# Two-layer graph attention on one core: pulls of edges in 5 runs, and where the list scatters are issued

## What was changed

The pulls become five: one of 512 edges and four of 32 edges for each window, each an indirect DMA with one index a window into a table of rows of 8 edges. They go ahead of all scatters. The chunks are ranked one tile sooner, the first two before tile 0, and their slots are made after the scores of a tile and not before them. All 392 scatters are issued in the first block; layer 0 has none, and the kept columns `slot_late` and `pay_late` go.

```diff
@@ -65,16 +65,17 @@
 CW = EPAD // CHUNKS
 CB = BLK // CHUNKS
 PAD_NODE = 4095
-PULL = 16
-PULLS = CAP // PULL
-PULL_ROWS = EPAD // PULL + 80
+PULL = 8
+TAIL_ROWS = 2 * CAP // PULL
+PULL_ROWS = EPAD // PULL + TAIL_ROWS
+
+
+RUNS = 4
+RUN = P // RUNS
 
 
 FAR = 8191
 NOWHERE = 127
-
-
-LATE = 19
 
 assert TILES == G * GT and EP * ER == E and ER % 2 == 0
 assert EJ * EQ == BLK and CHUNKS * CB == BLK and EPAD >= E
...
@@ -317,7 +313,7 @@
 
         def chunks_of(i):
 
-            return [c for c in range(CHUNKS) if c * (TILES - 2) // CHUNKS == i]
+            return [c for c in range(CHUNKS) if c * (TILES - 1) // CHUNKS - 1 == i]
 
         @block.sync
         def _(sp):
...
@@ -419,20 +415,17 @@
                         bounds_check=last_slot, oob_is_err=False).then_inc(scattered, 16)
 
             pool.wait_ge(empty_out, 16)
-            for i in range(TILES):
-                if i == PULL_STEP:
-                    pool.wait_ge(pull_ready, 1)
-                    pool.wait_ge(pack_out, 16 * (EJ + 1))
-                if PULL_STEP <= i < PULL_STEP + 4:
-                    for j in range((i - PULL_STEP) * PULLS // 4, (i - PULL_STEP + 1) * PULLS // 4):
-                        pool.indirect_dma_start(
-                            out=pulled[:, j * PULL:(j + 1) * PULL], out_offset=None, in_=pack_d,
-                            in_offset=bass.IndirectOffsetOnAxis(ap=pull_idx[:, j:j + 1], axis=0),
-                            bounds_check=last_pull, oob_is_err=False).then_inc(pulled_in, 16)
-                for c in chunks_of(i - 2):
-                    if c < LATE:
-                        scatter(c)
-            pool.wait_ge(scattered, 16 * LATE * CB)
+            pool.wait_ge(pull_ready, 1)
+            pool.wait_ge(pack_out, 16 * (EJ + 1))
+            for j in range(1 + RUNS):
+                cols = slice(OWN * P + (j - 1) * RUN, OWN * P + j * RUN) if j else slice(0, OWN * P)
+                pool.indirect_dma_start(
+                    out=pulled[:, cols], out_offset=None, in_=pack_d,
+                    in_offset=bass.IndirectOffsetOnAxis(ap=pull_idx[:, j:j + 1], axis=0),
+                    bounds_check=last_pull, oob_is_err=False).then_inc(pulled_in, 16)
+            for c in range(CHUNKS):
+                scatter(c)
+            pool.wait_ge(scattered, 16 * BLK)
 
         @block.scalar
...
@@ -555,7 +548,7 @@
                     transpose_h(i + 1, 1)
                 multiply(i, 1)
                 if i == LIST_STEP + 1:
-                    turn_lists(1 + max(c for n in range(i - 1) for c in chunks_of(n)))
+                    turn_lists(1 + max(c for n in range(-1, i - 1) for c in chunks_of(n)))
                 for c in chunks_of(i - 1):
                     add_ranks(c)
             pe.wait_ge(va_scored, 2 * KC)
...
@@ -685,11 +677,10 @@
             def slot_chunk(c):
                 cols = slice(c * CB, (c + 1) * CB)
                 dve.wait_ge(ranked, c + 1)
-                to = slot_T[:, cols] if c < LATE else slot_late[:, (c - LATE) * CB:(c - LATE + 1) * CB]
                 then(dve.tensor_tensor(turned_rank[:, :], aux[c % 2][:, 0:CB], way[:, cols], ALU.mult), slot_math)
                 then(dve.tensor_scalar(over[:, :], aux[c % 2][:, 0:CB], CAP + 0.5, 1.0e6, ALU.is_gt, ALU.mult), slot_math)
                 then(dve.tensor_tensor(over[:, :], over[:, :], turned_rank[:, :], ALU.add), slot_math)
-                then(dve.tensor_tensor(to, over[:, :], slot0[:, cols], ALU.add), slots_done)
+                then(dve.tensor_tensor(slot_T[:, cols], over[:, :], slot0[:, cols], ALU.add), slots_done)
 
             def score_w1(k):
...
@@ -709,9 +700,11 @@
             then(dve.tensor_scalar(odd_i[:, :], wid_i[:, :], 1, None, ALU.bitwise_and), consts)
             then(dve.tensor_copy(shift[:, :], odd_i[:, :]), consts)
             then(dve.tensor_copy(back[:, :], back_i[:, :]), consts)
-            then(dve.tensor_copy(order[:, :], iota[:, 0:PULLS]), consts)
-            then(dve.scalar_tensor_tensor(out=order[:, OWN_PULLS:PULLS], in0=back[:, :], scalar=shift[:, :],
-                                          in1=iota[:, OWN_PULLS:PULLS], op0=ALU.mult, op1=ALU.add), consts)
+            then(dve.memset(order[:, 0:1], 0.0), consts)
+            then(dve.tensor_scalar(order[:, 1:1 + RUNS], iota[:, 0:RUNS], float(STEP), float(OWN * P // PULL),
+                                   ALU.mult, ALU.add), consts)
+            then(dve.scalar_tensor_tensor(out=order[:, 1:1 + RUNS], in0=back[:, :], scalar=shift[:, :],
+                                          in1=order[:, 1:1 + RUNS], op0=ALU.mult, op1=ALU.add), consts)
             then(dve.tensor_scalar(shift[:, :], shift[:, :], float(WIN), None, ALU.mult), consts)
             then(dve.tensor_scalar(node0[:, :], wid[:, :], float(WIN), None, ALU.mult), consts)
...
@@ -720,26 +713,26 @@
             statistics(1)
             first_rows()
             slot_bases()
+            for c in chunks_of(-1):
+                rank_chunk(c)
             dve.wait_ge(weights_in, 16 * (KC + 2))
             for i in range(TILES):
                 if i + 2 < TILES:
                     statistics(i + 2)
                 for c in chunks_of(i):
                     rank_chunk(c)
-                for c in chunks_of(i - 2):
-                    slot_chunk(c)
                 if i == LIST_STEP:
                     list_by_dst()
                 if VA_STEP <= i and i - VA_STEP < KC:
                     score_w1(i - VA_STEP)
                 score(i)
+                for c in chunks_of(i - 1):
+                    slot_chunk(c)
             merge_shared()
-            dve.wait_ge(late_kept, 1)
 
 
 def attend(nc, x, bias, va_d, loc_d, list_d, table0, table1, x1_d, al_d, ident,
-           idx0, idx0_last, idx0_first, idx0_last_first, loc0, loc0_last, a_src, a_dst, iota, nid,
-           slot_late, pay_late):
+           idx0, idx0_last, idx0_first, idx0_last_first, loc0, loc0_last, a_src, a_dst, iota, nid):
     RING = 2 * RC
     with ExitStack() as ctx:
...
@@ -940,13 +931,6 @@
                         out=ring[:, t % 2, blocks(c), :][:, q, :], out_offset=None, in_=table0,
                         in_offset=bass.IndirectOffsetOnAxis(ap=idx, axis=0),
                         bounds_check=last_row, oob_is_err=False).then_inc(gathered[r % RING], 16)
-                late = BLK - LATE * CB
-                for b in range(r * late // (TILES * RC), (r + 1) * late // (TILES * RC)):
-                    pool.indirect_dma_start(
-                        out=list_d, out_offset=bass.IndirectOffsetOnAxis(ap=slot_late[:, b:b + 1], axis=0),
-                        in_=pay_late[:, b:b + 1], in_offset=None,
-                        bounds_check=last_slot, oob_is_err=False).then_inc(scattered, 16)
-            pool.wait_ge(scattered, 16 * (CHUNKS - LATE) * CB)
 
         @block.scalar
         def _(act):
```

More of the change, by code:

```diff
@@ L147, in build @@
                 a_dst = sb0("a_dst", [P, TILES, H])
-                slot_late = sb0("slot_late", [P, BLK - LATE * CB], U32)
-                pay_late = sb0("pay_late", [P, BLK - LATE * CB])
                 lists_and_project(nc, x, src, dst, w0, att_src, att_dst, w1, a1, pack_d, last_d, win_d, va_d, loc_d,
                                   list_d, table0, ident, found, found_last, shift, idx0, idx0_last, idx0_first,
-                                  idx0_last_first, loc0, loc0_last, a_src, a_dst, iota, nid, slot_late, pay_late)
+                                  idx0_last_first, loc0, loc0_last, a_src, a_dst, iota, nid)
                 attend(nc, x, bias, va_d, loc_d, list_d, table0, table1, x1_d, al_d, ident,
-                       idx0, idx0_last, idx0_first, idx0_last_first, loc0, loc0_last, a_src, a_dst, iota, nid,
-                       slot_late, pay_late)
+                       idx0, idx0_last, idx0_first, idx0_last_first, loc0, loc0_last, a_src, a_dst, iota, nid)
             idx1 = sb("idx1", [P, RC, NWP], U32)
@@ L165, in lists_and_project @@
                       table0, ident, found, found_last, shift, idx0, idx0_last, idx0_first, idx0_last_first, loc0,
-                      loc0_last, a_src, a_dst, iota, nid, slot_late, pay_late):
+                      loc0_last, a_src, a_dst, iota, nid):
     LEN = EJ * P
     AHEAD = 3
-    PULL_STEP = 1
     LIST_STEP = 6
     VA_STEP = 17
-    OWN_PULLS = OWN * P // PULL
+    STEP = RUN // PULL
     with ExitStack() as ctx:
@@ L199, in lists_and_project @@
         pack = sb("pack", [EQ, LEN], I32)
-        tail_pack = sb("tail_pack", [80, PULL], I32)
+        tail_pack = sb("tail_pack", [TAIL_ROWS // 2, 2 * PULL], I32)
         part_i = [sb(f"part_i{k}", [EQ, LEN], I32) for k in range(3)]
@@ L213, in lists_and_project @@
         first = sb("first", [NWP, 1])
-        pull_f = sb("pull_f", [NWP, PULLS])
-        pull_idx = sb("pull_idx", [NWP, PULLS], U32)
+        pull_f = sb("pull_f", [NWP, 1 + RUNS])
+        pull_idx = sb("pull_idx", [NWP, 1 + RUNS], U32)
         pulled = sb("pulled", [NWP, CAP], I32)
```

(18 more changed lines are left out.)

## What the kernel has to compute

```python
h = jnp.maximum(_layernorm(x, axis=-1), 0.0)
x = x + L0(h, ...)
h = jnp.maximum(_layernorm(x, axis=-1), 0.0)
x = x + L1(h, ...)

def L0(x, edge_index, W, att_src, att_dst, bias):      # slope 0.2, H = 4, C = 256
    xp = (x @ W).reshape(N, H, C)
    a_src = jnp.einsum('nhc,hc->nh', xp, att_src)
    a_dst = jnp.einsum('nhc,hc->nh', xp, att_dst)
    e = jax.nn.leaky_relu(a_src[src] + a_dst[dst], 0.2)          # with self loops
    m = jax.ops.segment_max(e, dst, num_segments=N)
    ee = jnp.exp(e - m[dst])
    alpha = ee / jax.ops.segment_sum(ee, dst, num_segments=N)[dst]
    out = jax.ops.segment_sum(xp[src] * alpha[:, :, None], dst, num_segments=N)
    return jax.nn.relu(out.reshape(N, H * C) + bias)

def L1(x, W, a, src, dst):                              # slope 0.1
    h = x @ W
    e = jnp.exp(-jax.nn.leaky_relu((h @ a_l)[src] + (h @ a_r)[dst], negative_slope=0.1))
    rowsum = jax.ops.segment_sum(e, src, num_segments=N)
    return jax.nn.elu(jax.ops.segment_sum(e[:, None] * h[dst], src, num_segments=N) / (rowsum[:, None] + 1e-5))
```

## Where the time went without the edit

| what | value |
|---|---|
| time, median of 3 (lowest to highest) | 2037.07 us (2032.43 to 2041.15) |
| profiled execution: its own time, its span | 2034.4 us, 2032.8 us |
| mean granted clock of TensorE | 0.839 of full |
| busy: PE, DVE, ACT, POOL | 1642.2, 1138.2, 400.8, 1384.3 us |
| DMA | 560.54 MB, mean 276 GB/s |

### One profiled run, no edit

How to read it: one execution, slowest core, us unless ns; L and a number is a source line. 1 busy time by engine, 2 the same in 40 slices (tenths; PEclk the granted TensorE clock), 3 DMA queues, 4 the chain that set the end, 5 groups by cost and what they waited for, 6 DMA issues and landing times. The chain is left out here.

```text
span 2032.8 us, 27674 instructions
## 1 busy us (share of the span) xinstructions
PE 1642.2 (81%) x10226; PEld 913.0 (45%) x10226; DVE 1138.2 (56%) x2763; ACT 400.8 (20%) x791; POOL 1384.3 (68%) x1331
## 2 busy tenths in 40 slices
PE   5885898796487678787877878824899999999995
PEld 2442444342244445454444545511455555555554
DVE  4885777876256666666666666752333344433341
ACT  2121122111011212112121221211222222222221
POOL 2477777773777777777777777307677777777730
PEclk9997999898577787777777767666899999999997
DMA  6331233321999999999999999429999999999951
GB/s 216 103 93 41 86 92 105 101 77 63 376 305 336 333 332 356 338 333 349 328 343 338 339 349 339 163 83 411 395 404 407 403 409 407 400 403 408 407 213 47
DMA packets 187999, 560.54 MB, mean 276 GB/s; under 512 B 46439, under 2 KB 51252, under 8 KB 187604
## 3 DMA queue, kind: packets, MB, share of 16 engines
q0 software_dynamic: 140832, 416.41, 56.1%
q1 hardware_dynamic: 43428, 129.15, 19.0%
q10 hardware_dynamic: 3600, 13.16, 1.6%
HBM read 553.70 MB, written 53.27 MB: 299 GB/s over the span
## 5 line engine op out<-in xcount | busy, mean ns | idle before, releaser
L939 POOL DMA_INDIRECT ring<-layer_rows,idx x360 | 387.5, 1076 | 122.2 <-issue 106.8
L1505 POOL DMA_INDIRECT ring<-layer_rows,idx x360 | 364.2, 1012 | 118.4 <-issue 107.9
L515 PE MATMUL mm<-w_sb,hT 128*128 128x512 f32 x800 | 368.9, 616 | 0.0
L416 POOL DMA_INDIRECT src_lists<-pay_T,slot_T x266 | 280.7, 1055 | 103.1 <-issue 83.5
L1071 PE MATMUL acc<-ring,weight 128*32 128x256 f32 (+1 forms) x3600 | 324.8, 484 | 7.2 <-DVE weight L1178 7.2
L515 PEld LDWEIGHTS mm<-w_sb,hT 128*128 128x128 f32 x800 | 155.4, 200 | 179.0 <-issue 179.0
L1567 PE MATMUL acc<-ring,weight 128*32 128x512 f32 x1600 | 200.7, 621 | 35.4 <-ACT weight L1515 35.4
L1071 PEld LDWEIGHTS acc<-ring,weight 128*32 128x32 f32 (+1 forms) x3600 | 148.0, 137 | 126.1 <-issue 84.1
L1022 PE MATMUL turned<-ident,edge_a 128*16 128x128 f32 (+1 forms) x125 | 39.3, 315 | 186.2 <-ACT score_T L964 146.6
L1143 DVE TENSOR_REDUCE highest<-wide 128x4 f32<-128x512 f32 x125 | 86.1, 689 | 174.4 <-PE wide L1038 172.3
L1600 PE MATMUL mm_l<-w_high,hT_high 128*128 128x512 f32 x400 | 167.6, 419 | 1.8 <-DVE y L1675 1.8
(11 more groups left out here) (234 smaller groups left out, 2279.5 us busy)
## 6 DMA issues: line engine op xcount, KB each, us to landing
layer_rows<-row_l ACTq DMA_DIRECT2D x25, 514.0 KB, 3.7
layer_rows<-row_l SPq DMA_DIRECT2D x25, 514.0 KB, 7.3
own<-layer_rows SPq DMA_DIRECT2D x25, 512.0 KB
x<-xb SPq DMA_DIRECT2D x25, 512.0 KB
x1t<-x SPq DMA_DIRECT2D x25, 512.0 KB, 8.8
xt<-in_x_dram SPq DMA_DIRECT2D x24, 512.0 KB
xb<-in_x_dram SPq DMA_DIRECT2D x24, 512.0 KB, 12.3
out_dram<-y SPq DMA_DIRECT2D x24, 512.0 KB
```

Of the source, the lines that this page charges most:

```text
L416: pool.indirect_dma_start(out=list_d, out_offset=bass.IndirectOffsetOnAxis(ap=slot_T[:, b:b + 1], axis=0), in_=pay_T[:, b:b + 1], in_offse ...
L515: last = pe.matmul(mm[k][:, f * HALF:(f + 1) * HALF], hT[k][:, c, :], w_sb[:, c, f * HALF:(f + 1) * HALF], start=c == 0, stop=c == KC - 1)
L939: pool.indirect_dma_start(out=ring[:, t % 2, blocks(c), :][:, q, :], out_offset=None, in_=table0, in_offset=bass.IndirectOffsetOnAxis(ap=i ...
L1505: pool.indirect_dma_start(out=fetched(t, c)[:, q, :], out_offset=None, in_=table1, in_offset=bass.IndirectOffsetOnAxis(ap=idx, axis=0), bo ...
```

## Measured

Slower: a run takes 3.4% more time than it did.

| what | before | after |
|---|---|---|
| time, median | 2035.83 us (10 runs) | 2102.49 us (9 runs, 2098.14 to 2114.95) |
| ratio to before, 95% interval | | 1.0342 [1.0315, 1.0369] |
| span of the profiled execution | 2032.8 us | 2100.6 us |
| first block, to the first gather of layer 0 | 505.8 us | 622.7 us |
| layer 0, from there to the first gather of layer 1 | 861.7 us | 816.5 us |

The change costs 3.4%, where a gain was forecast. The blocks add up to the difference of the spans: +116.9 - 45.2 - 3.9 = +67.8 us.

What follows compares the result with a forecast made beforehand. GpSimd's issue of indirect DMAs was taken to set layer 0's gather stretch, not the first stage. From 2037 us, 96 us later start and 115 us back in layer 0 made 2018 us, range 1972 to 2056 us.

Steps and rivals of the forecast that it cites:

- GpSimd's rate: On GpSimd, each scatter was to take 1.37 us, so 392 in a row in the first stage take 537 us.
- The first block: All 392 scatters on GpSimd, the first at about 60 us, were to start layer 0's gathers 96 us later.
- VectorE's wait for the pulled lists: In the first stage, VectorE was to get the lists before tile 6, so this wait goes; no separate size given.
- the step that failed: In layer 0, without 126 scatters, a tile was to take 27.0 us instead of 31.6, giving 115 us back.
- TensorE's need: In layer 0, TensorE was said to need about 24.6 us a tile, being busy seven to eight tenths.
- The way to the other side: TensorE's low clock and landing waits hold layer 0 at 28.7 us a tile: 73 us back, 2060 us; no own chance.

## Looking back

### Why the prediction was wrong

**The main cause.** The 126 scatters were moved out of layer 0, where GpSimd's time is one limit of three that lie close together, to the end of the first block, where GpSimd had 13.7 us free and beyond that alone sets when the block ends. There they cost 152.5 us. With them in layer 0, and the new pulls and ranks kept, GpSimd's last scatter of the block went at 447.2 us, the block ended with the other engines, and the first gather of layer 0 went at 470.2 us; with all 392 in the first block GpSimd issued until 614.4 us, the last 144 us of it while no other engine had an instruction, and the first gather went at 622.7 us. Layer 0 gave back only 45 us for them. With the scatters put back in layer 0 the kernel took 1994.48 us, 1.9% less than the kernel before; with them moved it took 2102.49 us.

**GpSimd's rate: right on average.** 1.37 us a scatter was forecast, and 392 of them took (613.38 - 70.72) / 391 = 1.388 us each. The pace was not one steady rate, though: 1.42 us each up to 470 us, and 1.30 us from there to 614 us, while nothing else ran. By the Trainium skill, page "DMA: Bandwidth & Descriptors", section "SWDGE vs HWDGE vs iDMA", the descriptors of a DMA issued from GpSimd are computed in software on that engine. The trace fits with that: it books each indirect DMA as about 1 us of GpSimd's own busy time.

**The first block: right in kind, short in size.** All 392 scatters on GpSimd's line were to start layer 0 96 us later, and it started 116.9 us later. The first scatter was to go at 60 us and went at 70.7 us, which is 10.7 of the 21 us: the slots of the first chunks stand behind the ranks of chunk 2 and the scores of tile 0. The rate gave about 7 us and the end of the block 3 us. The forecast also said that VectorE's wait for the pulled lists would go. In the kernel before it was 18.5 us, and it went, but behind GpSimd's line of scatters that was worth nothing; with the 126 scatters left in layer 0, the pulls and ranks started layer 0 at 470.2 us and not at 505.8.

**Layer 0: the step that failed.** The forecast took the 404 GB/s of layer 1 for the rate that layer 0's 10.8 MB a tile could reach, got 26.7 us a tile for the DMA, took 27.0, and so 115 us back. In the changed kernel layer 0 moved 357 GB/s at a DMA share (the mean busy share of the core's 16 DMA engines) of 1.00, and took 29.65 us a tile from gather to gather, and 45 us came back to the first gather of layer 1. Here lie 70 us of the error. The trace of the kernel before had the warning, in its windows of layer 0 (the last three figures are TensorE's granted clock, the DMA share and GB/s):

```profile
800.00:900.00 100.00, 80.40 (x669) 49.05 (x661) 64.46 (x152) 20.59 (x50) 77.34 (x72) 0.73 0.99 342
900.00:1000.00 100.00, 75.44 (x645) 45.42 (x643) 64.06 (x152) 19.08 (x48) 78.04 (x73) 0.75 1.00 340
1000.00:1100.00 100.00, 78.99 (x681) 47.38 (x680) 66.80 (x162) 19.18 (x49) 76.06 (x72) 0.74 0.99 337
```

The share was 0.98 to 1.01 from 600 to 1200 us: the DMA engines were full at 338 GB/s while GpSimd was full as well, and the rate was taken for GpSimd's doing alone. That DMA traffic holds the changed kernel's layer 0 was shown twice. With 91.7 MB of gathered rows not fetched the time from first to last gather fell from 741.3 to 691.6 us. With `places`, four loads a tile that SyncE issues, cut from 640 columns to 8, it fell to 695.1 us. Rows gathered in even order brought nothing (750.8 us). The Trainium skill, page "Trainium Kernel Development and Optimization", section "Key Constraints", says that DMAs issued from the SyncE, ScalarE and GpSimd queues run on the same 16 DMA engines and interleave. The trace agrees: 0.32 MB a tile less in SyncE's loads sped up GpSimd's gathers by 46 us.

**TensorE's need: too low as well, by all that shows.** The forecast gave it 24.6 us a tile, which was its busy time before the change, 78% of a tile, at a mean clock of about 0.74. With the 91.7 MB not fetched a tile took 27.7 us, with TensorE busy 92.6% at a clock of 0.73 to 0.79 and the DMA share at 0.80 to 0.85. That TensorE set this tile is read from these shares; no run tested it. If it did, an estimate of what a free DMA would have given back is 25 x (31.6 - 27.7), some 98 us, still less than the first block's 117 us.

**The way to the other side: the right stretch, another limit.** The forecast's strongest way to a slower kernel was layer 0 held at 28.7 us a tile by TensorE's low clock and waits on landings, and 2060 us. Layer 0 was the stretch that fell short, but DMA held it, at 29.65 us, and the first block was longer besides: 2018 + 21 + 70 - 4 = 2105 us, where the last term is layer 1 and 2102.49 us was measured.

### What to carry to other kernels

Before work is moved off the engine that bounds a stage, find the stage's second and third limit at the rates that this stage shows, and not a neighbour's: GpSimd stood at 31.6, DMA at 29.65 and TensorE, as far as can be read, at 27.7 us a tile, so that 7 us of issues a tile were worth 2. Where the work goes, count its full price beyond the slack. Here GpSimd's last scatter of the first block went at 613.4 us and not at 447.2, 166.2 us for 126 scatters; from it to the first gather of layer 0 it was 9.3 us and not 23.0, so that 13.7 us had been free, and the rest is the 152.5 us paid. And time the parts of a change apart: here the pulls and ranks alone were worth 41 us.

### What the runs showed of the hardware

TensorE's granted clock followed its work. With 39% of layer 0's adding matmuls left out, the clock's mean over stretches of 100 us fell from between 0.73 and 0.78 to between 0.59 and 0.70, the mean adding matmul took 558 ns and not 491, and both TensorE's busy time and layer 0 stayed as they were; a busy share without the clock beside it says little of the room that TensorE has. The Trainium skill, page "TensorE: Matmul & The Clock Gate", Part 1, says that a monitor of the array's activity sets what share of the clock's pulses passes, and that the throttled state is the default. The trace agrees, with 0.50 granted in the 144 us without a matmul.

A DMA share of 0.98 to 1.02 stood beside 338, 357 and 370 GB/s in three versions of layer 0 (the kernel before, the changed one, and the one with `places` cut to 8 columns), and one of 1.03 beside 406 GB/s in layer 1. The share says that the DMA engines are full, not how much they move. What beyond the `places` loads keeps layer 0's rate below layer 1's stays open.

An indirect DMA's price on GpSimd depended on what ran beside it. In one row of scatters it was 1.42 us from one to the next while the other engines and the DMA worked (281 of them, from 70.7 to 470 us), and 1.30 us while nothing else ran (111, to 614 us). What makes the difference was not tested.
